# Layer norm and routing merged into one phase, expert weights loaded at its start and split by VectorE alone

## The chip, the cores and the metric

The kernel runs on one core of a Trainium2 chip. The metric is the device time of one execution in microseconds (us). TensorE (PE), VectorE (DVE), ScalarE (ACT), GpSimd (POOL) and SyncE (SP) each run their own instruction stream and meet through semaphores. The kernel is written in blocks ("phases"): each gives every engine a piece of program, and a barrier of all engines stands between two phases.

## The reference

Two transformer layers on x of shape (4, 512, 256), that is 2048 tokens of width 256, all float32. Each layer is an attention and a mixture of experts, each on a layer norm of x and added to x. The two mixtures, which this change concerns, are:

```
# layer 0: 8 experts, w_router (256, 8), w_fc (8, 256, 256), w_proj (8, 256, 256)
top_vals, top_idx = top_k(x @ w_router, 2);  probs = softmax(top_vals)
out = sum over the two chosen e of probs_e * (square(relu(x @ w_fc[e])) @ w_proj[e])

# layer 1: 16 experts, gate_w (256, 16), w1 and w3 (16, 256, 176), w2 (16, 176, 256)
probs = softmax(x @ gate_w);  topk_w, topk_i = top_k(probs, 2);  topk_w /= sum(topk_w)
out = sum over the two chosen e of topk_w_e * ((silu(x @ w1[e]) * (x @ w3[e])) @ w2[e])
```

## The kernel before

Tokens stand in 16 tiles of 128 rows, four tiles to a batch, four batches. x stays in SBUF (`all_x`). Since a product of two float32 numbers is made of reduced-precision products, every matmul operand is a pair: a high part, made by a cast on ScalarE, and a low part, original minus high, made by a subtraction on VectorE. `split_matmul` (L50, L51, L52) makes three matmuls of it. Casting and subtracting a weight is called splitting here; it is done in place, in pieces of four experts.

For each mixture the phases are:

- **Layer norm** (`layernorm_phase`, class `LayerNorm`). VectorE makes statistics of a batch (L157, L161, L165), ScalarE the root (L189), VectorE scale and offset (L171, L174), ScalarE the normalised rows `xn` (L197), TensorE turns them (L213, eight transposes a batch), ScalarE casts the high parts (L204), VectorE subtracts the low parts (L183). SP loads the router's weight (L897) and stores each batch of `xn` to `token_rows` in HBM (L233); it waits for these stores to land before the phase closes.
- **Routing** (`route_phase`). SP first loads the expert weights: "up" (w_fc, or w1 and w3; L903) and "down" (L907). GpSimd fills constant tables (L1001 to L1010). TensorE makes the logits, six matmuls of 512 tokens a batch; ScalarE copies them (L1066) and TensorE turns them back, four transposes a batch (L1030). VectorE then takes them up (L1108 in layer 0, L1110 in layer 1), finds the two largest, marks the choices (L1126, L1128), and waits for TensorE's ranks and counts (L1037 to L1041). From these come the slot of each choice (L1142 to L1157), one-hot tables (L1159 to L1165), TensorE's product of those (L1049), the places (L1169 to L1173) and the experts of each slot (L1174 to L1184). Then GpSimd gathers the rows of the first four slots from `token_rows` (L932).
- **Splits of the up weights**, in the same phase: 2 pieces in layer 0 (128x2048 each), 4 in layer 1 (128x2816 each). ScalarE casts (L1060) the first half of the pieces after the exponential and the rest after the marks. GpSimd subtracts the first half (L1014), VectorE the rest (L1098) as the last thing of the phase.
- **Experts** (`experts_phase`), which first splits the down weights (L1350, L1381), and what follows it; the change leaves these as they are.

Nothing is reordered by a scheduler: each engine's order is that of the program text, and what an instruction waits for is its semaphores. DMAs that SP issues share one queue in the order of issue; the gathers are issued by GpSimd.

Tiles are named by layer and phase: `l0mr_` and `l1mr_` are routing, `l0f_` and `l1f_` live through the mixture, `l1w_xnT` is the turned, normalised x, `l1f_up_lo` holds the up weights as loaded and then their low parts.

## Time and profile before

| | us |
|---|---|
| median of 3 runs | 1547.89 (1546.54 to 1548.91) |
| the profiled execution, its own time | 1549.57 |
| its span, first to last instruction | 1547.8 |
| layer 0: layer norm phase, from | 758.17 |
| layer 0: routing phase, from | 777.50 |
| layer 0: experts phase, from | 821.46 |
| layer 1: layer norm phase, from | 1312.65 |
| layer 1: routing phase, from | 1331.97 |
| layer 1: experts phase, from | 1388.83 |

Over the span TensorE is busy 82%, VectorE 68%, ScalarE 57%, GpSimd 36%; the granted TensorE clock averages 0.919. Layer norm and routing are 63.3 us of layer 0 and 76.2 us of layer 1, 9% of the span together, and TensorE is mostly idle in them. A timeline row reads: start in us, busy us, engine, line, operation, tile written <- tiles read, shape, and how many instructions it merges; in brackets the idle time before it and what released it. An instruction's busy time includes a time in which it had started and was held up.

### The profile page before, as it was taken

To read this page: it belongs to the slowest core of one execution; us is meant where nothing else is said; L and a number is where in the kernel's file an instruction comes from. 1 tells how busy PE (TensorE), PEld (TensorE's weight loads), DVE (VectorE), ACT (ScalarE), POOL (GpSimd) and SP (SyncE) were. 2 spreads that over 40 slices of the span, in tenths; PEclk is the share of its full clock that TensorE was granted. 3 is DMA by queue.
4 is the path that set the end of the run, shared out by engine and by line. 5 is a ranking of instruction groups with operands and counts; after the bars stand their busy time and mean duration, and the time that the engine had idled before them with its cause. 6 is when DMAs were issued, how large, how long until landed. Compare 5 with 4: busy or idle time off the path is not lost. (4 is left out here: it accounts for less than half of the span.)

```text
span 1547.8 us, 28755 instructions
## 1 busy us (share of the span) xinstructions
PE 1264.3 (82%) x8658; PEld 1106.9 (72%) x8659; DVE 1047.6 (68%) x2721; ACT 881.5 (57%) x2306; POOL 559.7 (36%) x814
## 2 busy tenths in 40 slices
PE   4799999999999999999646883778888887418993
PEld 3798989999998989898525772656666666207882
DVE  6576767767676767767565446578888885595444
ACT  5455655555555656556424553577877874435551
POOL 4122222323131332312015770264454452055772
PEclk9899999999999999999757996979999999658996
DMA  4000000000000000000133333855455400722336
GB/s 133 1 22 1 21 1 21 0 20 0 0 20 0 20 0 20 0 1 1 44 119 100 103 101 112 215 77 70 59 65 60 54 0 1 239 57 68 102 102 201
DMA packets 73275, 86.39 MB, mean 56 GB/s; under 512 B 6992, under 2 KB 65792, under 8 KB 73216
## 3 DMA queue, kind: packets, MB, share of 16 engines
q1 hardware_dynamic: 64000, 60.49, 17.3%
q0 software_dynamic: 9216, 25.18, 5.4%
q8 instruction: 30, 0.49, 0.1%
q14 instruction: 29, 0.24, 0.1%
HBM read 61.52 MB, written 24.12 MB: 55 GB/s over the span
## 5 line engine op out<-in xcount | busy, mean ns | idle before, releaser
L462 POOL TENSOR_TENSOR l0a_probs<-l0a_probs,a_inverse 128x128 f32<-128x128 f32 x64 | 25.6, 400 | 513.8 <-DVE a_inverse L769 513.8
L671 ACT ACTIVATE l0a_probs<-a_score,a_shift 128x128 f32<-128x128 f32 (+3 forms) x256 | 134.0, 526 | 69.6 <-DVE a_shift L764 63.4
L1819 ACT ACTIVATE a_probs<-a_score,a_shift 128x128 f32<-128x128 f32 (+3 forms) x256 | 134.3, 534 | 26.5 <-DVE a_shift L1891 25.4
L1908 DVE TENSOR_TENSOR a_pT_lo<-a_turn,a_pT_hi 128x384 fp32r<-128x384 f32 (+1 forms) x192 | 113.9, 595 | 47.3 <-ACT a_pT_hi L1830 47.3
L759 DVE CUSTOM_DVE_ANT_0 a_score<-a_score,l0c_causal_row 128x128 f32<-128x128 f32 (+3 forms) x256 | 123.3, 502 | 4.6 <-PE a_score L52 2.1
L777 DVE TENSOR_TENSOR a_pT_lo<-a_turn,a_pT_hi 128x384 fp32r<-128x384 f32 (+1 forms) x192 | 114.8, 598 | 13.8 <-ACT a_pT_hi L681 12.4
L681 ACT CAST a_pT_hi<-a_turn 128x384 fp32r<-128x384 f32 (+1 forms) x192 | 97.2, 511 | 43.6 <-PE a_turn L552 42.8
L1830 ACT CAST a_pT_hi<-a_turn 128x384 fp32r<-128x384 f32 (+1 forms) x192 | 93.4, 529 | 38.6 <-PE a_turn L1735 38.6
L1891 DVE TENSOR_REDUCE a_shift<-a_score 128x1 f32<-128x128 f32 (+3 forms) x256 | 111.7, 478 | 4.3 <-PE a_score L1727 4.3
L1735 PE MATMUL a_turn<-all_ident,a_probs 128*128 128x128 f32 x640 | 105.5, 282 | 5.8 <-POOL a_probs L1701 5.0
L1701 POOL TENSOR_SCALAR a_probs<-a_probs,a_inverse 128x256 f32<-128x256 f32 (+2 forms) x192 | 109.6, 587 | 0.0
L464 POOL TENSOR_SCALAR l0a_probs<-l0a_probs,a_inverse 128x256 f32<-128x256 f32 (+2 forms) x192 | 109.2, 586 | 0.0
L552 PE MATMUL a_turn<-l0c_to_order,l0a_probs 128*128 128x128 f32 x640 | 102.7, 275 | 5.5 <-POOL l0a_probs L464 5.5
L1726 PE MATMUL a_score<-l_ks,l_qs 128*128 (+4 forms) x256 | 73.2, 314 | 31.8 <-ACT a_probs L1819 23.7
L732 DVE SCALAR_TENSOR_TENSOR a_qT_lo<-a_proj,a_bias_all,a_qT_hi 128x256 fp32r<-128x256 f32 x128 | 56.1, 479 | 60.7 <-ACT a_qT_hi L655 60.7
L50 PE MATMUL a_score<-a_kT_hi,a_qT_hi 128*128 128x128 f32 (+3 forms) x256 | 94.3, 368 | 1.8 <-DVE a_qT_lo L732 1.8
L552 PEld LDWEIGHTS a_turn<-l0c_to_order,l0a_probs 128*128 128x128 f32 x640 | 79.8, 141 | 21.3 <-POOL l0a_probs L464 6.2
L655 ACT ACTIVATE a_qT_hi<-a_proj,a_bias_all 128x256 fp32r<-128x256 f32 x128 | 53.7, 471 | 69.3 <-PE a_proj L52 69.3
L1743 PE MATMUL a_out<-a_pT_hi,a_both_parts 128*128 128x512 f32 (+3 forms) x256 | 80.5, 325 | 9.5 <-DVE a_oT_lo L1897 9.1
L50 PE MATMUL a_out<-a_pT_hi,a_v_hi 128*128 128x512 f32 (+3 forms) x256 | 80.3, 314 | 4.6 <-DVE a_pT_lo L777 4.5
L50 PE MATMUL a_proj<-a_wv_hi,l_xnT_hi 128*128 128x256 f32 x256 | 77.9, 304 | 7.5 <-DVE a_kT_lo L732 6.8
L51 PE MATMUL a_score<-a_kT_lo,a_qT_hi 128*128 128x128 f32 (+3 forms) x256 | 83.1, 325 | 0.0
(381 smaller groups left out, 4552.0 us busy)
## 6 DMA issues: line engine op xcount, KB each, us to landing
l_qs<-qk_parts SPq DMA_DIRECT2D x56, 128.0 KB, 4.8
l_ks<-qk_parts SPq DMA_DIRECT2D x56, 128.0 KB, 8.6
qk_parts<-p_parts SPq DMA_DIRECT2D x16, 384.0 KB, 3.5
l1f_up_lo<-in_L_ffn_w_dram SPq DMA_DIRECT2D x4, 1408.0 KB, 11.8
token_rows<-ln_xn SPq DMA_DIRECT2D x8, 512.0 KB, 2.9
l1f_up_lo<-choice_outs SPq DMA_DIRECT2D x8, 512.0 KB, 7.4
all_x<-in_L_attn_x_dram SPq DMA_DIRECT2D x4, 512.0 KB, 5.5
l0a_w_raw<-in_L_attn_Wk_dram SPq DMA_DIRECT2D x8, 256.0 KB, 2.7
```

What stands on the lines that cost most here:

```text
L50: pe.matmul(out, sh, mh, start=start, stop=False)
L464: last = pool.tensor_scalar(rows, rows, by, 1.0, ALU.mult, ALU.mult)
L552: last = pe.transpose(turn_bank[group % 2][:, col:col + P], probs[u % 2][:, TRI[i] + k * P:TRI[i] + (k + 1) * P], to_order[:, :])
L671: last = act.activation(probs[u % 2][:, TRI[i]:TRI[i] + (i + 1) * P], score_bank[bank][:, col:col + (i + 1) * P], ACT.Exp, bias=shift[:, u ...
L681: act.copy(pT[0][:, at:at + width], turn_bank[group % 2][:, 0:width]).then_inc(turn_high, 1)
L759: last = dve.tensor_tensor_reduce(out=rows, in0=rows, in1=causal_row[:, SEQ - (i + 1) * P:], scale=1.0, scalar=LOWEST, op0=ALU.add, op1=AL ...
L777: dve.tensor_tensor(pT[1][:, at:at + width], turn_bank[group % 2][:, 0:width], f32(pT[0][:, at:at + width]), ALU.subtract).then_inc(turn_r ...
L1701: last = pool.tensor_scalar(rows, rows, by, 1.0, ALU.mult, ALU.mult)
L1735: last = pe.transpose(turn_bank[group][:, col:col + P], probs[v % 4][:, TRI[i] + k * P:TRI[i] + (k + 1) * P], ident[:, :])
L1819: last = act.activation(probs[u % 4][:, TRI[i]:TRI[i] + (i + 1) * P], score_bank[bank][:, col:col + (i + 1) * P], ACT.Exp, bias=shift[:, u ...
L1891: last = dve.reduce_max(shift[:, u % 4, c:c + 1], score_bank[bank][:, col:col + (i + 1) * P], AX.X, negate=True)
L1908: dve.tensor_tensor(pT[v % 2][1][:, at:at + width], turn_bank[group][:, 0:width], f32(pT[v % 2][0][:, at:at + width]), ALU.subtract).then_ ...
```

## The change

In both layers the layer norm before the mixture moves into `route_phase`; `layernorm_phase` is left for the first norm only. There is one barrier less, and the two parts are interleaved by hand:

- **SP** issues the router's load, then all expert loads, and only then the four stores of the normalised rows. The phase has no wait of SP's for the stores; instead GpSimd waits for them before the gathers and VectorE before `tile_hit`, since `xn` shares its memory with the one-hot tables `row_hit` and `marks`. The small tiles `logits_T`, `hit` and `picked` share another piece of memory.
- **TensorE** makes the logits of batch 0 ahead of turning batch 3, and turns the logits back between the batches. Two PSUM banks hold the logits of the four batches where there were four.
- **ScalarE** casts the router before the first root. It waits for the up weights after the high parts of batch 3, casts the first piece there, and copies the logits of batches 1 to 3 after it. The rest of the first half follows, ahead of the exponential; the other pieces follow the exponential.
- **VectorE** subtracts every piece: the first half after the low parts and ahead of the logits, one piece ahead of the wait for the counts, and what is left ahead of the wait for the product of the tables. In layer 0 that is one, one and none, in layer 1 two, one and one.
- **GpSimd** subtracts none.

```diff
 def route_phase(...)
+        xn = m.sb("xn", [P, BATCH, BT, DM])
+        spare = xn[:, :, :, :].rearrange("p b t d -> p (b t d)")
-        row_words = m.sb("row_words", [P, CHOICES * P // 2])
+        row_words = spare[:, 0:CHOICES * P // 2]
-        made_bank = [m.ps(f"made{b}") for b in range(BATCH)]
+        made_bank = [m.ps(f"made{b}") for b in range(2)]
...
         def _(sp):
+            loads.start_router(sp, router_dram)
             loads.start(sp, ups, down)
+            for b in range(BATCH):
+                sp.wait_ge(norm.xn_ready, norm.batches + b + 1)
+                sp.dma_start(rows_dram[...], xn[:, b, :, :]).then_inc(rows_stored, 16)
...
         def _(pool):
-            for n, (high, low) in enumerate(pieces[:EARLY]):
-                pool.wait_ge(up_done, n + 1)
-                pool.tensor_tensor(low, f32(low), f32(high), ALU.subtract).then_inc(up_split, 1)
+            pool.wait_ge(rows_stored, 16 * BATCH)
             pool.wait_ge(places_ready, 1)
...
         def _(pe):
+            norm.turn(pe, 0)
+            norm.turn(pe, 1)
+            norm.turn(pe, 2)
+            pe.wait_ge(router_split, 1)
+            logits_of(0)
+            norm.turn(pe, 3)
+            logits_of(1)
+            logits_turned(0)
+            logits_of(2)
+            logits_turned(1)
+            logits_of(3)
+            logits_turned(2)
+            logits_turned(3)
...
         def _(act):
+            act.wait_ge(loads.up_loaded, loads.up_count)
+            high_pieces(pieces[:1])
+            for b in range(1, BATCH):
+                copy_logits(b)
+            high_pieces(pieces[1:EARLY])
             act.wait_ge(shifted, 1)
...
         def _(dve):
+            low_pieces(pieces[:EARLY], 0)
...
+            low_pieces(pieces[EARLY:EARLY + 1], EARLY)
             dve.wait_ge(counted, 1)
...
+            dve.wait_ge(rows_stored, 16 * BATCH)
             dve.tensor_tensor(tile_hit[:, :, :], ...)
...
+            low_pieces(pieces[EARLY + 1:], EARLY + 1)
             dve.wait_ge(table_ready, 1)
...
-            low_pieces(pieces[EARLY:], EARLY)
```

ScalarE in layer 1, from the last high parts to the marks, in the kernel before (`l1w_up_hi` is a cast of a piece of up weights, `l1mr_logits_T` a copy of logits):

```order
L204 CAST l1w_xnT_hi<-ln_turned 128x512 x6
L219 UNCONDITIONAL_BRANCH
L1053 UNCONDITIONAL_BRANCH
L1056 CAST l1mr_router_hi<-l1f_router 128x32
L1066 COPY l1mr_logits_T<-l1mr_made 16x512 x4
L1069 ACT_TABLE_LOAD
L1069 ACTIVATE l1mr_probs<-l1mr_probs 128x256
L1060 CAST l1w_up_hi<-l1f_up_lo 128x2816 x2
L1074 ACTIVATE l1mr_marks<-l1mr_tile_hit,l1mr_row_code 128x32x48
```

and the same engine and place in the changed kernel, where the copies of logits go to `l1mr_scratch` and the marks to `l1mr_xn`:

```order
L1079 COPY l1mr_scratch<-l1mr_made 16x512
L204 CAST l1w_xnT_hi<-l1mr_table_bank 128x512
L204 CAST l1w_xnT_hi<-l1mr_turned 128x512
L1073 CAST l1w_up_hi<-l1f_up_lo 128x2816
L1079 COPY l1mr_scratch<-l1mr_made 16x512 x3
L1073 CAST l1w_up_hi<-l1f_up_lo 128x2816
L1101 ACT_TABLE_LOAD
L1101 ACTIVATE l1mr_probs<-l1mr_probs 128x256
L1073 CAST l1w_up_hi<-l1f_up_lo 128x2816 x2
L1105 ACTIVATE l1mr_xn<-l1mr_tile_hit,l1mr_row_code 128x32x48
```

The first cast of up weights, and with it the wait for their load, now stands ahead of three of the four copies of logits.

VectorE in layer 1, from the marks of the choices to the first step on the counts, in the kernel before:

```order
L1128 TENSOR_TENSOR l1mr_hits_bf<-l1mr_hit 128x256
L1130 TENSOR_TENSOR l1mr_stat<-l1mr_top 128x16
L1131 RECIPROCAL l1mr_stat<-l1mr_stat 128x16
L1133 TENSOR_TENSOR l1f_share<-l1mr_top,l1mr_stat 128x16 x2
L1142 TENSOR_TENSOR l1mr_square<-l1mr_count_bank,l1mr_full 128x256
```

and in the changed kernel:

```order
L1170 TENSOR_TENSOR l1mr_hits_bf<-l1mr_scratch 128x256
L1172 TENSOR_TENSOR l1mr_stat<-l1mr_top 128x16
L1173 RECIPROCAL l1mr_stat<-l1mr_stat 128x16
L1175 TENSOR_TENSOR l1f_share<-l1mr_top,l1mr_stat 128x16 x2
L1128 TENSOR_TENSOR l1f_up_lo<-l1f_up_lo,l1w_up_hi 128x2816
L1185 TENSOR_TENSOR l1mr_square<-l1mr_count_bank,l1mr_full 128x256
```

A split (L1128) now stands between the shares and L1185, which waits for the counts.

VectorE in layer 1, the end of the routing phase in the kernel before:

```order
L1165 TENSOR_TENSOR l1mr_row_words<-l1mr_row_ids,l1mr_part_f 128x1024 x4
L1169 COPY l1mr_table<-l1mr_table_bank 128x96
L1170 SCALAR_TENSOR_TENSOR l1mr_put_f<-l1mr_table 128x48
L1171 SCALAR_TENSOR_TENSOR l1mr_put_f<-l1mr_table,l1mr_own_row 128x48
L1172 SCALAR_TENSOR_TENSOR l1f_put_at<-l1mr_put_f 128x48
L1173 TENSOR_SCALAR l1f_gather_at<-l1f_put_at 128x48
L1174 TENSOR_TENSOR l1mr_row_words<-l1mr_tile_ids,l1mr_tiles_to 128x768
L1176 TENSOR_REDUCE l1mr_expert_f<-l1mr_row_words 128x48
L1177 TENSOR_SCALAR l1mr_expert_f<-l1mr_expert_f 128x48
L1181 COPY l1mr_packed<-l1mr_expert_f 128x12
L1183 SCALAR_TENSOR_TENSOR l1mr_packed<-l1mr_expert_f,l1mr_packed 128x12 x5
L1184 CAST l1f_experts_of<-l1mr_packed 128x12
```

followed by two splits (L1098). In the changed kernel the rows around the table read:

```order
L1209 TENSOR_TENSOR l1mr_xn<-l1mr_row_ids,l1mr_part_f 128x1024 x4
L1128 TENSOR_TENSOR l1f_up_lo<-l1f_up_lo,l1w_up_hi 128x2816
L1214 COPY l1mr_table<-l1mr_table_bank 128x96
L1215 SCALAR_TENSOR_TENSOR l1mr_put_f<-l1mr_table 128x48
L1216 SCALAR_TENSOR_TENSOR l1mr_put_f<-l1mr_table,l1mr_own_row 128x48
```

One split stands ahead of the wait for the table, and none behind the packing of the experts.

## Rows read from the trace of the kernel before

**Rows 1.** Timeline of GpSimd, layer 1, routing (start, us, operation, idle before)

```profile
1354.54 12.19 POOL L1014 TENSOR_TENSOR l1f_up_lo<-l1f_up_lo,l1w_up_hi 128x2816 fp32r<-128x2816 f32 x2 [21.18 <-ACT l1w_up_hi L1060]
...
1382.35 0.95 POOL L932 DMA_INDIRECT l1f_rows<-token_rows,l1f_gather_at  x1 [0.30 <-issue]
1383.60 2.77 POOL L932 DMA_INDIRECT l1f_rows<-token_rows,l1f_gather_at  x1 [0.30 <-issue]
1388.83 0.56 POOL L1267 MEMSET l1me_h<- 128x256 f32 x2 [2.47 <-POOLq L940]
```

**Rows 2.** Timeline of VectorE, layer 1, routing

```profile
1333.39 0.42 DVE L1104 TENSOR_TENSOR l1mr_order<-l1mr_ids 128x256 f32<-128x256 f32 x1 [0.89 <-POOL l1mr_before L1010]
1342.26 0.42 DVE L1110 TENSOR_REDUCE l1mr_stat<-l1mr_logit_bank 128x16 f32<-128x256 f32 x1 [8.44 <-PE l1mr_logit_bank L1030]
...
1352.65 0.42 DVE L1142 TENSOR_TENSOR l1mr_square<-l1mr_count_bank,l1mr_full 128x256 f32<-128x256 f32 x1 [1.90 <-PE l1mr_count_bank L1041]
...
1354.68 6.01 DVE L1147 TENSOR_SCALAR l1mr_base<-l1mr_base 128x16 f32<-128x16 f32 x1
...
1377.85 0.26 DVE L1169 COPY l1mr_table<-l1mr_table_bank 128x96 f32<-128x96 f32 x1 [0.92 <-PE l1mr_table_bank L1049]
...
1382.47 6.08 DVE L1098 TENSOR_TENSOR l1f_up_lo<-l1f_up_lo,l1w_up_hi 128x2816 fp32r<-128x2816 f32 x2
```

**Rows 3.** Instructions on L1151, layer 1 (ns min/median/max, first and last start)

```profile
L1151 DVE TENSOR_TENSOR l1mr_picked<-l1mr_hit,l1mr_slots x2: 410/3118/5827, 1361.2 to 1366.9; 128x256 f32<-128x256 f32 x2
```

**Rows 4.** Timeline of VectorE, layer 0, routing

```profile
788.43 0.29 DVE L1108 COPY l0mr_probs<-l0mr_logit_bank 128x128 f32<-128x128 f32 x1 [9.27 <-PE l0mr_logit_bank L1030]
...
795.01 0.29 DVE L1142 TENSOR_TENSOR l0mr_square<-l0mr_count_bank,l0mr_full 128x128 f32<-128x128 f32 x1 [0.65 <-PE l0mr_count_bank L1041]
...
795.66 4.45 DVE L1144 TENSOR_TENSOR l0mr_square<-l0mr_order,l0mr_tiles_of 128x64 f32<-128x64 f32 x1
...
800.61 0.17 DVE L1147 TENSOR_SCALAR l0mr_base<-l0mr_base 128x8 f32<-128x8 f32 x1
```

**Rows 5.** Timeline of GpSimd, layer 0, routing

```profile
795.54 4.50 POOL L1014 TENSOR_TENSOR l0f_up_lo<-l0f_up_lo,l0f_up_hi 128x2048 fp32r<-128x2048 f32 x1 [16.64 <-ACT l0f_up_hi L1060]
...
815.32 2.65 POOL L932 DMA_INDIRECT l0f_rows<-token_rows,l0f_gather_at  x1 [0.30 <-issue]
...
821.80 0.56 POOL L1267 MEMSET l0me_h<- 128x256 f32 x2 [2.58 <-POOLq L940]
```

**Rows 6.** Timeline of SP, layer 1, layer norm and routing

```profile
1312.65 0.41 SPq L897 DMA_DIRECT2D l1f_router<-in_L_ffn_gate_w_dram  x1
...
1331.97 10.83 SPq L903 DMA_DIRECT2D l1f_up_lo<-in_L_ffn_w_dram  x4
```

**Rows 7.** Timeline of ScalarE, layer 1, routing

```profile
1335.34 0.57 ACT L1066 COPY l1mr_logits_T<-l1mr_made 16x512 f32<-16x512 f32 x1 [3.14 <-PE l1mr_made L52]
...
1351.92 4.98 ACT L1060 CAST l1w_up_hi<-l1f_up_lo 128x2816 fp32r<-128x2816 f32 x2 [8.32 <-DMA l1f_up_lo<-in_L_ffn_w_dram]
```

**Rows 8.** The page's DMA issues (number, KB each, us from issue to landing)

```profile
l1f_up_lo<-in_L_ffn_w_dram SPq DMA_DIRECT2D x4, 1408.0 KB, 11.8
token_rows<-ln_xn SPq DMA_DIRECT2D x8, 512.0 KB, 2.9
```

**Rows 9.** Timeline of TensorE: layer 0 last transposes, layer 1 router matmuls

```profile
773.95 1.94 PE L213 MATMUL ln_turned<-all_ident,ln_xn 128*128 128x128 f32 x8 [2.24 <-DVE l_xnT_lo L183]
...
1332.96 0.63 PE L51 MATMUL l1mr_made<-l1w_xnT_lo,l1mr_router_hi 128*16 128x512 f32 x1
1333.39 0.63 PE L52 MATMUL l1mr_made<-l1w_xnT_hi,l1mr_router_lo 128*16 128x512 f32 x1
...
1339.55 0.39 PE L51 MATMUL l1mr_made<-l1w_xnT_lo,l1mr_router_hi 128*16 128x512 f32 x1
1339.78 0.40 PE L52 MATMUL l1mr_made<-l1w_xnT_hi,l1mr_router_lo 128*16 128x512 f32 x1
```

**Rows 10.** Timeline of ScalarE, layer 0, first cast of up weights

```profile
793.57 1.88 ACT L1060 CAST l0f_up_hi<-l0f_up_lo 128x2048 fp32r<-128x2048 f32 x1
```

99 lines of the change are left out of this document (56 added, 43 removed).

## The prediction

> **What bounds the kernel now.** I read the page first (engine shares, the 40 slices, the chain), then the waits and the timeline of the two stretches that the change touches, engine by engine. The change leaves attention, the experts and the joins alone, so only two stretches matter: layer 0 from 758.2 us (layer norm starts) to 821.5 us (experts phase starts), and layer 1 from 1312.7 to 1388.8 us, as in the table above. Both are chains of short steps with barriers at both ends, in which VectorE does nearly everything after the logits; what counts is when each stretch ends. Four things are to be seen.
>
> First, VectorE is held up by GpSimd. In layer 1 GpSimd splits two pieces of expert weights in 12.19 us [rows 1]. In just that time VectorE's L1147, a tensor_scalar of 128x16, takes 6.01 us [rows 2] and one of the pair L1151 takes 5.83 us where the other takes 0.41 [rows 3]; in layer 0 the same L1147 takes 0.17 us. There L1144 takes 4.45 us [rows 4] beside one GpSimd split of 4.50 us [rows 5]. Second, VectorE waits long for the logits: in layer 1 L1110 starts at 1342.26 us after 8.44 us of nothing [rows 2]; in layer 0 it is 9.27 us [rows 4]. The 24 router matmuls start only when the whole layer norm phase has closed. Third, the up weights are issued at 1331.97 us [rows 6] and ScalarE can cast them at 1351.92 us, after 8.32 us of waiting for the DMA [rows 7]. Fourth, the tail: a gather's issue that takes 0.95 us alone takes 2.77 us when it meets VectorE's last splits [rows 1, 2], 2.65 us in layer 0 [rows 5], and the next phase starts only after the fourth.
>
> **Layer 1, step by step.** Times are of the trace before; what moves is given as a shift.
>
> (a) Logits. The four up loads (5.77 MB) took 1351.92 - 1331.97 = 19.95 us from first issue to ScalarE's start [rows 6, 7, 8]. Now they follow the router's load, issued at 1312.65 and 0.41 us long [rows 6], so they land at about 1313.1 + 20.0 = 1333.0. ScalarE now waits for them between the first and the second copy of the logits (first order excerpt), so they gate the rest: first cast 2.5 us (two take 4.98, [rows 7]) to 1335.5; copy 0.57 [rows 7] to 1336.1; four transposes (0.4) and the last six router matmuls on TensorE. These start 0.43 us apart at the clock's lower level (1.2 GHz) and 0.23 apart at the upper (2.4 GHz) [rows 9], so 2.6 or 1.4 us; then a copy and its hop 0.9, so 1340.0 or 1338.9. The second cast ends at 1342.5 or 1341.4, and VectorE's second split (half of 6.08 us, [rows 2]) at 1345.7 or 1344.5. With a memset and L1104's twin (0.42, [rows 2]; 0.6 with their hops) the logits are taken up at 1346.3 or 1345.2 where they were at 1342.26: +4.0 or +2.9. I take **+3.4**. Nothing hides this: the early splits stand ahead of the logits on VectorE.
>
> (b) The third split, 3.04 us, stands in the wait for the counts, which was 1.90 us long [rows 2]: **+1.1**. Its cast is ready: ScalarE follows the exponential with it at once, while VectorE still picks the experts.
>
> (c) The stalls go: 6.01 - 0.17 [rows 2, 4] and 5.83 - 0.41 [rows 3]: **-11.3**. GpSimd then has nothing but tables and gathers here.
>
> (d) The fourth split, 3.04 us, stands in the wait for the table, which was 0.92 us [rows 2]: **+2.1**.
>
> (e) The tail. The next phase came at 1388.83 [rows 1]. With the splits gone from there, the fourth gather takes 0.95 instead of 2.77 us [rows 1], which is -1.8; the phase's close came 2.47 us after it [rows 1], and in layer 0 GpSimd waited 2.58 us in the same place [rows 5] with VectorE long done, so that close is GpSimd's own and stays. VectorE's tail ended at 1382.47 + 6.08 = 1388.55, 0.28 us before the phase; now it ends with the packing, well ahead. I take **-2.0**.
>
> Sum of layer 1: +3.4 + 1.1 - 11.3 + 2.1 - 2.0 = **-6.7**.
>
> **Layer 0.** The up loads are 2.1 MB, issued 19 us earlier than before, and gate nothing. (a) ScalarE must now wait for the router's load and cast it before the table load for the square root; I add 0.25 us to the first normalisation (0.4 at most), and the first six router matmuls go between two sets of transposes that were waiting for VectorE, which pushes the last transposes (773.95 us, 1.94 long, [rows 9]) by 0.3 to 0.5. From their end, at 776.5, TensorE has three batches of six matmuls, 2.6 us each at the lower level, four sets of transposes (0.45) and the last copy with its hops (1.1): 786.6 at the lower level throughout, about 783 at the upper. Before, such matmuls began at the lower level and ended at the upper [rows 9], so I take 785.3, a little nearer the slow end, against 788.43 [rows 4]: **-3.1**. (b) The second split waits for ScalarE: its cast started at 793.57 after the exponential and takes 1.88 [rows 10]. Shifted by -3.1 it ends at 792.3, the split (2.2, as 2048 elements of the 2816 that took 3.04) at 794.7, and the count step starts then, where it started at 795.01 [rows 4]: net of (a) and (b) **-0.3**. (c) The stall: 4.45 us for 128x64, where 128x256 took 0.42: **-4.2**. (d) No piece is left for the table wait: **0**. (e) The third gather 0.95 instead of 2.65 [rows 5]: **-1.7**. Sum of layer 0: **-6.2**. What is late next in both layers is GpSimd's four gathers and the close of the phase.
>
> Both: **-12.9 us**. The profiled execution took 1549.57 us (span 1547.8), so this one would be at 1536.7; the median shown is 1547.89, 1.7 us less, hence **1535.0 us**.
>
> **Edits costed at nothing.** The stores of the normalised rows now stand behind all expert loads on SP's queue, and VectorE waits for them before tile_hit (their memory is used again), GpSimd before the gathers. The loads are 5.77 + 2.88 = 8.65 MB; at the 289 GB/s of (a) they end 29.9 us after 1313.1, at 1343, and 2.1 MB of stores at the same rate at 1350.3; at four unshared landings of 2.9 us [rows 8] in a row, at 1354.6. Tile_hit is due at 1362, so 7 us cover it. Sharing the scratch tiles adds no instruction. The tables of GpSimd now run under the statistics of the norm, where nobody waits for them.
>
> A rule speaks against term (e). The rows show gathers' issues stretched from 0.95 to 2.77 and 2.65 us beside VectorE's subtraction with both inputs in SBUF [rows 1, 2, 5]. The Trainium skill, page "SBUF — State Buffer", section "Who interferes with whom", says that such a tensor_tensor contends with a GpSimd instruction that reads SBUF, and infers that generating descriptors is not held up by it. The trace agrees with the first half by its 4.45 us beside 4.50 us; with the second it does not. By the rule (e) would give nothing and the sum would be -9.2, 1538.7 us; the measured rows decide for -12.9.
>
> **The rivals.**
> 1. *The forecast*, -11 to -15.7 with the clock levels of (a) in both layers: 1532.2 to 1536.9. Chance 0.66.
> 2. *The cover is thinner*: up loads land 2 to 4 us later than after 20 us because they now share the start of the phase with other work, or gathers gain nothing. Every us of a late load moves layer 1's logits by one: -6 to -10, 1538 to 1542. For it: (a) has no slack. Against it: same four loads, same queue, empty DMA engines. Chance 0.14.
> 3. *A faster front*: TensorE at the upper level through both norms, the logits of layer 0 up 2 us more, less waiting for casts: -15.7 to -18, 1530 to 1532. Chance 0.10.
> 4. *The stores are late*: if they land after 1362, VectorE stands at tile_hit. It decides from 7 us later than I reckon; at 6 us past that point 1541.0. Chance 0.04.
> 5. *The stalls are not GpSimd's*, say a delay in fetching code at that place: then (c) brings nothing, its 15.5 us are not won, and the splits are pure addition: +2.6, 1550.5, within what counts as the same. Against it: three stalls begin and end with GpSimd's splits. Chance 0.03.
> 6. *Slower*: the four up loads, now under the layer norm, run below 5.77 MB / 32.9 us = 175 GB/s instead of 289. Then ScalarE, blocked at that wait with the second logits copy behind it, holds TensorE and VectorE in layer 1 by more than 12.9 us. At 150 GB/s they take 38.5 us, 18.5 more: +5.6, 1553.5. Against it: layer norm touches no HBM until its stores, which queue behind. Chance 0.03.
>
> **How the numbers follow.** The likeliest is 1535.0. For 8 in 10 I take rival 1 whole and most of 2 and 3: 1531.0 to 1541.5. About 3.1 us, 0.2%, is what a measurement of this kernel can tell from no change. Faster by more: rivals 1 to 4, 0.93 (a little of 2 and 4 ends near no change); same 0.04; slower 0.03.
>
> **What would show it.** VectorE's twins of L1147, L1151 and L1144 at 0.17, 0.4 and 0.23 us; no GpSimd row on the up weights; ScalarE's first cast in layer 1 20 us after the first up load; the logits of layer 1 taken up some 3 to 4 us later in the stretch and of layer 0 some 3 us earlier; each third and fourth gather 0.95 us; the stretch of layer 0 57 us long (63.3 before) and that of layer 1 69.5 (76.2). A tile_hit with idle time before it, released by the store of the rows, would make it wrong, as would casts that wait longer than 20 us.

## The result and the profile after

| | before | changed kernel |
|---|---|---|
| median (lowest to highest) | 1547.22 (1545.62 to 1548.91), 4 runs | 1529.77 (1529.07 to 1531.81), 4 runs |
| ratio, 95% interval | 1 | 0.9889 [0.9873, 0.9905] |
| the profiled execution, its span | 1549.57, 1547.8 | 1530.43, 1528.7 |
| mean granted clock | 0.919 | 0.928 |

The change is 17.45 us faster, where 12.9 had been forecast; 1529.77 lies 5.2 us under the 1535.0 and outside the range. Measured once more on another chip (run e5 below) the ratio was 0.9912 [0.9890, 0.9934], which is 13.6 us of 1547.22, so about 15.5 us, the mean of the two, is the fairer figure. By e5 alone the time would lie inside the range.

The two stretches, in us from the start of each (the request of the router weights; it ends, as in the prediction, at SyncE's next request in layer 0 and at GpSimd's memset of h in layer 1):

| | before | change | shift | forecast shift |
|---|---|---|---|---|
| layer 0: logits taken up | 30.26 | 23.23 | -7.03 | -3.1 |
| layer 0: first step on the counts | 36.84 | 32.49 | -4.35 | -0.3 |
| layer 0: places ready | 53.92 | 45.32 | -8.60 | -4.5 |
| layer 0: end | 63.29 | 53.55 | -9.74 | -6.2 |
| layer 1: logits taken up | 29.61 | 33.84 | +4.23 | +3.4 |
| layer 1: first step on the counts | 40.00 | 45.24 | +5.24 | +4.5 |
| layer 1: places ready | 66.10 | 62.09 | -4.01 | -4.7 |
| layer 1: end | 76.18 | 70.28 | -5.90 | -6.7 |

The stretches give -15.6 us. The other 3.5 of the 19.1 us between the spans lie outside them, 2.3 of these ahead of layer 0's, in code that is the same. Over the fourteen profiles of this study that first part ends between 753.5 and 759.1 us, whatever the kernel, so the 2.3 us are within its chance.

TensorE in layer 0, timeline, the answer to [rows 9] (start, us, operation, in brackets the idle time before it):

```profile
767.46 1.09 PE L213 MATMUL l0mr_rank_bank<-all_ident,l0mr_xn 128*128 128x128 f32 x4 [1.39 <-DVE l_xnT_lo L183]
768.34 1.06 PE L213 MATMUL l0mr_count_bank<-all_ident,l0mr_xn 128*128 128x128 f32 x4
...
770.05 0.63 PE L52 MATMUL l0mr_made<-l_xnT_hi,l0mr_router_lo 128*8 128x512 f32 x1
770.48 0.63 PE L50 MATMUL l0mr_made<-l_xnT_hi,l0mr_router_hi 128*8 128x512 f32 x1
770.90 0.55 PE L51 MATMUL l0mr_made<-l_xnT_lo,l0mr_router_hi 128*8 128x512 f32 x1
771.29 0.40 PE L52 MATMUL l0mr_made<-l_xnT_hi,l0mr_router_lo 128*8 128x512 f32 x1
771.64 0.63 PE L213 MATMUL l0mr_table_bank<-all_ident,l0mr_xn 128*128 128x128 f32 x4
...
773.16 0.39 PE L52 MATMUL l0mr_made<-l_xnT_hi,l0mr_router_lo 128*8 128x512 f32 x1
773.39 0.40 PE L50 MATMUL l0mr_made<-l_xnT_hi,l0mr_router_hi 128*8 128x512 f32 x1
```

The turning of batch 3 begins 15.78 us into the stretch, exactly where it began before (773.95 - 758.17); the logits of batch 0 stand in what was a gap of 2.24 us. From 771.29 on a router matmul takes 0.40 us instead of 0.63, and the 18 that follow the turning of batch 3 stand 0.23 us apart instead of 0.43: the upper level. Before, 13 of the 24 had run at the lower one, until 783.6.

VectorE, timeline of layer 0 and layer 1, the answers to [rows 4] and [rows 2]:

```profile
779.09 0.29 DVE L1150 COPY l0mr_probs<-l0mr_logit_bank 128x128 f32<-128x128 f32 x1 [1.02 <-PE l0mr_logit_bank L1030]
...
786.14 2.29 DVE L1128 TENSOR_TENSOR l0f_up_lo<-l0f_up_lo,l0f_up_hi 128x2048 fp32r<-128x2048 f32 x1 [1.11 <-ACT l0f_up_hi L1073]
788.35 0.28 DVE L1185 TENSOR_TENSOR l0mr_square<-l0mr_count_bank,l0mr_full 128x128 f32<-128x128 f32 x1
...
788.99 0.22 DVE L1187 TENSOR_TENSOR l0mr_square<-l0mr_order,l0mr_tiles_of 128x64 f32<-128x64 f32 x1
...
1323.04 3.09 DVE L1128 TENSOR_TENSOR l1f_up_lo<-l1f_up_lo,l1w_up_hi 128x2816 fp32r<-128x2816 f32 x1 [5.14 <-ACT l1w_up_hi L1073]
1329.49 3.09 DVE L1128 TENSOR_TENSOR l1f_up_lo<-l1f_up_lo,l1w_up_hi 128x2816 fp32r<-128x2816 f32 x1 [3.35 <-ACT l1w_up_hi L1073]
...
1333.14 0.42 DVE L1152 TENSOR_REDUCE l1mr_stat<-l1mr_logit_bank 128x16 f32<-128x256 f32 x1
...
1341.54 3.08 DVE L1128 TENSOR_TENSOR l1f_up_lo<-l1f_up_lo,l1w_up_hi 128x2816 fp32r<-128x2816 f32 x1
1344.54 0.41 DVE L1185 TENSOR_TENSOR l1mr_square<-l1mr_count_bank,l1mr_full 128x256 f32<-128x256 f32 x1
...
1346.57 0.17 DVE L1190 TENSOR_SCALAR l1mr_base<-l1mr_base 128x16 f32<-128x16 f32 x1
...
1347.23 0.76 DVE L1194 TENSOR_TENSOR l1mr_scratch<-l1mr_scratch,l1mr_slots 128x256 f32<-128x256 f32 x2
...
1349.49 1.76 DVE L1203 TENSOR_TENSOR l1mr_tile_hit<-l1mr_tile_ids,l1mr_part_f 128x1536 bf16<-128x1536 bf16 x1
...
1357.51 3.08 DVE L1128 TENSOR_TENSOR l1f_up_lo<-l1f_up_lo,l1w_up_hi 128x2816 fp32r<-128x2816 f32 x1
1360.51 0.25 DVE L1214 COPY l1mr_table<-l1mr_table_bank 128x96 f32<-128x96 f32 x1
```

The stalls are gone: L1190, the twin of the 6.01 us, takes 0.17; the pair of L1194 0.76 together; L1187, the twin of the 4.45 us, 0.22. L1203 has no idle time before it, so the stores of the rows were covered. VectorE waits for ScalarE's casts ahead of both early splits, and the logits of layer 1 come only after them.

ScalarE's first cast and GpSimd's gathers in layer 1, timeline, the answers to [rows 7] and [rows 1]:

```profile
1320.47 2.54 ACT L1073 CAST l1w_up_hi<-l1f_up_lo 128x2816 fp32r<-128x2816 f32 x1 [3.42 <-DMA l1f_up_lo<-in_L_ffn_w_dram]
```

```profile
1362.43 1.09 POOL L922 DMA_INDIRECT l1f_rows<-token_rows,l1f_gather_at  x1 [61.74 <-DVE l1f_gather_at L1218]
1363.82 0.97 POOL L922 DMA_INDIRECT l1f_rows<-token_rows,l1f_gather_at  x1 [0.31 <-issue]
1365.10 0.95 POOL L922 DMA_INDIRECT l1f_rows<-token_rows,l1f_gather_at  x1 [0.30 <-issue]
1366.35 0.95 POOL L922 DMA_INDIRECT l1f_rows<-token_rows,l1f_gather_at  x1 [0.31 <-issue]
1369.58 0.56 POOL L1310 MEMSET l1me_h<- 128x256 f32 x2 [2.27 <-POOLq L930]
```

The cast starts 21.2 us into the stretch and the four gathers take 0.95 to 1.09 us each. TensorE, timeline of layer 1, waits with ScalarE, and from the second of its last six router matmuls on they start 0.37 to 0.43 us apart again:

```profile
1323.54 0.42 PE L1030 MATMUL l1mr_logit_bank<-all_ident,l1mr_scratch 16*128 16x16 f32 x4 [4.01 <-ACT l1mr_scratch L1079]
...
1324.92 0.63 PE L50 MATMUL l1mr_made<-l1w_xnT_hi,l1mr_router_hi 128*16 128x512 f32 x1
```

### The profile page after: what moved, and what is told of

It reads as the page before. It is cut to its first block and busy times, and to the rows that moved or that the text cites. A ratio compares the mean times of both kernels' runs of the same rounds, so it can differ in the third digit from the quotient of the medians.

```text
span 1528.7 us, 28711 instructions
## 1 busy us (share of the span) xinstructions
PE 1250.2 (82%) x8627; PEld 1100.5 (72%) x8659; DVE 1039.3 (68%) x2724; ACT 881.7 (58%) x2306; POOL 540.9 (35%) x811
## 3 DMA queue, kind: packets, MB, share of 16 engines
q1 hardware_dynamic: 64000, 60.49, 17.5%
## 5 line engine op out<-in xcount | busy, mean ns | idle before, releaser
L720 DVE TENSOR_TENSOR a_v_lo<-a_proj,a_v_hi 128x512 fp32r<-128x512 f32 x64 | 44.2, 691 | 56.9 <-ACT a_v_hi L645 56.9
```

## The experiments

All were run against the kernel before. What is open: why layer 0's logits came 3.9 us earlier than forecast; whether the stalls, the load and the tail are worth what the sum gave them; and what the change leaves undone. Two theories stood for layer 0. **Clock**: the logits of batch 0 fill TensorE's gap, so its clock rises earlier. **Order**: only the missing phase boundary counts.

| | ratio to before, 95% interval | median | layer 0 logits, end | layer 1 logits, end |
|---|---|---|---|---|
| e1 turning in order | 0.9919 [0.9897, 0.9941] | 1533.60 | 26.89, 57.22 | 32.68, 69.15 |
| e2 before, kept warm | 0.9992 [0.9977, 1.0006] | 1545.12 | 28.76, 61.74 | 29.80, 76.97 |
| e3 merging alone | 0.9930 [0.9907, 0.9953] | 1536.22 | 23.95, 56.88 | 23.27, 70.61 |
| e4 splits alone | 0.9943 [0.9920, 0.9966] | 1536.80 | 29.93, 60.11 | 30.05, 70.37 |
| e5 the change again | 0.9912 [0.9890, 0.9934] | 1533.10 | 23.24, 53.70 | 32.51, 69.01 |
| e6 last splits in the tail | 0.9882 [0.9861, 0.9903] | 1528.90 | 23.94, 52.62 | 32.21, 69.55 |
| e7 late loads | 1.0045 [1.0022, 1.0068] | 1555.23 | 30.93, 61.38 | 50.01, 86.40 |
| e8 logits first | 0.9849 [0.9831, 0.9867] | 1525.38 | 23.25, 52.43 | 24.09, 65.19 |
| e9 change, kept warm | 0.9875 [0.9852, 0.9899] | 1528.79 | 23.24, 53.61 | 32.06, 68.50 |
| e10 down casts early | 0.9862 [0.9836, 0.9887] | 1527.87 | 23.26, 53.63 | 34.66, 71.09 |
| e11 both | 0.9840 [0.9813, 0.9867] | 1521.22 | 23.25, 52.38 | 23.35, 64.33 |
| e12 first quarter early | 0.9846 [0.9827, 0.9865] | 1520.98 | 23.25, 52.41 | 23.89, 63.20 |

Medians of one kernel move by some microseconds between chips (change: 1529.8 and 1533.1), the stretches far less. The code behind layer 1's stretch lasts 157.4 to 159.8 us in twelve of the profiles, but 163.5 in e7 and 164.5 in e1. So a step is read from the stretches, and the ratio says whether the whole follows.

**e1, the turning in order.**

```diff
             norm.turn(pe, 2)
+            norm.turn(pe, 3)
             pe.wait_ge(router_split, 1)
             logits_of(0)
-            norm.turn(pe, 3)
             logits_of(1)
```

(ScalarE copies the logits of batch 0 behind batch 3's high parts, to fit.)

> The changed kernel, but TensorE turns batch 3 before the first logits are made (in the change, the logits of batch 0 stand between the turning of batches 2 and 3). No phase boundary comes back. In the change the turning of batch 3 begins 15.8 us into the phase of layer 0, which is also where it began before, so the 2.2 us ahead of it are a gap again. Clock theory (the logits of batch 0 in that gap keep TensorE busy, so that its granted clock is at the upper level from 15.2 us on): the gap leaves the clock at the lower level through the turning (0.97 us a half instead of 0.63) and some 13 of the 24 router matmuls (0.43 apart instead of 0.23), the logits of layer 0 are taken up at about 27 us instead of 23.2 and the kernel is 3.9 us slower than the change, 1533.7 (0.9912 of the kernel before). Order theory (only that the logits need not wait for a boundary counts; the clock rises at the same time whatever the order): logits at 23.9, 0.7 us slower, 1530.5. In layer 1 both say nothing moves, since VectorE there waits for the expert weights.

TensorE's timeline of this kernel, layer 0:

```profile
771.00 1.08 PE L213 MATMUL l0mr_table_bank<-all_ident,l0mr_xn 128*128 128x128 f32 x4 [2.24 <-DVE l_xnT_lo L183]
771.88 1.06 PE L213 MATMUL l0mr_turned<-all_ident,l0mr_xn 128*128 128x128 f32 x4
772.59 0.78 PE L50 MATMUL l0mr_made<-l_xnT_hi,l0mr_router_hi 128*8 128x512 f32 x1
...
775.30 0.63 PE L50 MATMUL l0mr_made<-l_xnT_hi,l0mr_router_hi 128*8 128x512 f32 x1
775.73 0.58 PE L51 MATMUL l0mr_made<-l_xnT_lo,l0mr_router_hi 128*8 128x512 f32 x1
776.15 0.40 PE L52 MATMUL l0mr_made<-l_xnT_hi,l0mr_router_lo 128*8 128x512 f32 x1
```

The gap of 2.24 us is back, batch 3 is turned at 15.8 us at the lower level, and the pitch goes to 0.23 us only at 776, after eight router matmuls. The logits come at 26.9 us, 3.65 later than in the change; layer 1 does not move. That is the clock theory's figure (about 27) and not the other's (23.9), though with eight matmuls at the lower level where some 13 were expected. The eight (0.20 each) and the slower turning (1.6 us instead of 1.0) make 2.2 of the 3.65; the other 1.4 is batch 0's own six matmuls, which had been done in the gap. So the fill pays twice.

**e2, the kernel before, kept warm.**

```diff
             for b in range(BATCH):
+                if warm is not None:
+                    for _i in range((24, 0, 4, 8)[b]):
+                        pe.transpose(warm[:, 0:P], ident[:, :], ident[:, :])
                 norm.turn(pe, b)
...
+            for _i in range(4):
+                pe.transpose(table_bank[:, 0:P], ident[:, :], ident[:, :])
             pe.wait_ge(router_split, 1)
```

> The kernel before, with transposes of the identity on TensorE in its idle time in both layers: 24 ahead of batch 0's turning, 4 ahead of batch 2's, 8 ahead of batch 3's, 4 ahead of the router matmuls. Their results go to a bank that nobody reads; nothing else is changed, and the phase boundary stays. Clock theory: the granted clock is at the upper level when the router matmuls begin, so 13 of them in layer 0 and 9 in layer 1 come 0.20 us closer together, and the turning of batch 3 saves 0.7 in each: 2.6 to 3.3 us in layer 0, 1.8 to 2.5 in layer 1, together 4.4 to 5.8 us faster than before, about 1542 (0.9967). Order theory: the clock does not answer to such work, or the router matmuls are not what the logits wait for; no change, or slower by up to 1 us where a transpose stands in the way.

In all nothing changed: the interval [0.9977, 1.0006] leaves out the clock theory's 0.9967 and holds the other's figure. But the other's reasons fail too, for the clock did answer and layer 0's logits came earlier. TensorE's timeline shows how:

```profile
772.41 1.22 PE L213 MATMUL ln_turned<-all_ident,ln_xn 128*128 128x128 f32 x8 [1.84 <-DVE l_xnT_lo L183]
775.57 0.80 PE L1027 MATMUL l0mr_table_bank<-all_ident 128*128 128x128 f32 x4 [1.94 <-PEq L219]
776.09 0.71 PE L50 MATMUL l0mr_made<-l_xnT_hi,l0mr_router_hi 128*8 128x512 f32 x1
776.60 0.63 PE L51 MATMUL l0mr_made<-l_xnT_lo,l0mr_router_hi 128*8 128x512 f32 x1
```

Batch 3 was turned at the upper level (1.22 us for what had taken 1.94), but the phase boundary is itself a gap of 1.94 us in which none of these transposes stands, and behind it the matmuls are 0.43 us apart again. Seven of them instead of 13 are in layer 0 (logits and end some 1.5 us earlier), eleven instead of ten in layer 1 (end 0.8 later). So filling the gaps of the norm did not carry the clock over the boundary; whether transposes behind batch 3's turning, up to the boundary, would have done so was not tried. The change takes the boundary away, and by e1 the gap ahead of batch 3 must be filled as well.

**e3 and e4, each half of the change alone.** e3 keeps the merged phase and gives the splits back to their old places:

```diff
+            for n, (high, low) in enumerate(pieces[:EARLY]):
+                pool.wait_ge(up_done, n + 1)
+                pool.tensor_tensor(low, f32(low), f32(high), ALU.subtract).then_inc(up_split, 1)
             pool.wait_ge(rows_stored, 16 * BATCH)
...
-            act.wait_ge(loads.up_loaded, loads.up_count)
-            high_pieces(pieces[:1])
             for b in range(1, BATCH):
                 copy_logits(b)
-            high_pieces(pieces[1:EARLY])
```

(and casts and VectorE's splits as in the kernel before). e4 is the kernel before with one move:

```diff
-            for n, (high, low) in enumerate(pieces[:EARLY]):
-                pool.wait_ge(up_done, n + 1)
-                pool.tensor_tensor(low, f32(low), f32(high), ALU.subtract).then_inc(up_split, 1)
...
+            low_pieces(pieces[:EARLY], 0)
             dve.wait_ge(table_ready, 1)
```

> One half of the change: layer norm and routing in one phase and the early loads, but the splits of the expert weights done as before (the first half cast after the exponential and split by GpSimd, the other half cast and split at the end of the phase). Theory that the gain is the sum of its terms: logits of layer 0 7.0 us earlier as in the change; in layer 1 ScalarE no longer waits for the weights between the logits, which are taken up at about 22.9 us of the phase instead of 33.8 in the change and 29.6 before, 6.7 earlier than before. The stalls (11.3 and 4.2 us) and the tails stay as before. Together 13.7 us faster than before, 1533.5 (0.9911), slower than the change by 3.7. If the stalls are not GpSimd's, the splits coming earlier changes nothing of them and the same number results; if instead the stalls grow because the splits now lie over longer instructions of VectorE, it is slower than that by up to 5 us.

> The other half of the change: the kernel before with its two phases, where GpSimd splits nothing; VectorE takes GpSimd's splits (two in layer 1, one in layer 0) just before it waits for the table. Stall theory (VectorE's and GpSimd's instructions hold each other up): the stalls go (11.3 us in layer 1, 4.2 in layer 0), VectorE has 6.2 and 2.3 us more to do, of which 0.9 and about 1 lie in its wait for the table: 6.0 and 2.9 us gained, 8.9 us faster than before, 1538.3 (0.9942). Rival (the stretched instructions are slow for a reason that stays): no stall goes, the splits are added, 6.6 us slower, 1553.8.

e4 met its figure: places 3.25 and 5.80 us earlier (2.9 and 6.0 expected), 0.9943. VectorE's timeline of e4 has the twin of the 6.01 us back at its short length, with nothing else changed ahead of it:

```profile
1347.22 0.17 DVE L1144 TENSOR_SCALAR l1mr_base<-l1mr_base 128x16 f32<-128x16 f32 x1
```

The stalls were GpSimd's. e3 gained 6.4 and 5.6 us in the stretches, 12.0 of the 13.7 expected. Its layer 0 had the logits 6.3 us earlier instead of 7.0 (see below at e6). Its layer 1 had the logits 6.3 us earlier and even 1.9 us of the stall as a gain, but the tail grew by 2.7, as two gathers met the splits instead of one. In it GpSimd splits earlier, and the stall has moved with it, to the instructions that now meet the split (VectorE's timeline of e3, layer 1, and GpSimd's):

```profile
1333.86 3.65 DVE L1166 CAST l1mr_top_id<-l1mr_top_at 128x32 f32<-128x32 uint32 x1
1337.54 6.62 DVE L1169 TENSOR_TENSOR l1mr_scratch<-l1mr_ids,l1mr_top_id 128x256 f32<-128x256 f32 x2
```

```profile
1331.34 12.19 POOL L1013 TENSOR_TENSOR l1f_up_lo<-l1f_up_lo,l1w_up_hi 128x2816 fp32r<-128x2816 f32 x2 [25.72 <-ACT l1w_up_hi L1076]
...
1365.78 3.82 POOL L922 DMA_INDIRECT l1f_rows<-token_rows,l1f_gather_at  x1 [0.30 <-issue]
1369.90 2.69 POOL L922 DMA_INDIRECT l1f_rows<-token_rows,l1f_gather_at  x1 [0.30 <-issue]
```

The twins of VectorE's two rows take 0.18 and 0.76 us in the change. The halves add up in layer 0 (6.4 + 3.2 = 9.6; the change 9.7) but not in layer 1 (5.6 + 5.8 = 11.4; the change 5.9 and 7.2): merging alone takes the logits at 23.3 us, the change only at 32.5 to 33.8, as it lets them wait for the weights. That is term (a) of layer 1 seen from the other side, and e8 acts on it.

**e5, the change again, and e6, the last splits back in the tail.** e5 has no edit. e6 against the change (layer 0's second split, layer 1's fourth):

```diff
-            low_pieces(pieces[EARLY:EARLY + 1], EARLY)
+            if mix.top_of_all:
+                low_pieces(pieces[EARLY:EARLY + 1], EARLY)
             dve.wait_ge(counted, 1)
...
-            low_pieces(pieces[EARLY + 1:], EARLY + 1)
             dve.wait_ge(table_ready, 1)
...
             dve.tensor_copy(to.experts_of[:, :], packed[:, :])
+            low_pieces(pieces[EARLY + (1 if mix.top_of_all else 0):], EARLY + (1 if mix.top_of_all else 0))
```

> The changed kernel once more, beside the kernels of this call, as their base and to see what of the trace repeats. Theory that the two phases carry the whole gain: they last 53.5 and 70.3 us again, the stretches outside them (the 755 us ahead, the 490 between, the 159 behind), whose code is the same, move by a microsecond or two either way and not to one side, and the ratio to the kernel before is 0.987 to 0.990. Rival (part of the 19 us between the two profiles is attention code that runs faster in the changed kernel): the 2.3 us ahead of the first phase and the 1.3 us between come back with the same sign.

> The changed kernel with its last split of each layer (layer 0's second, which it has in the wait for the counts, and layer 1's fourth, which it has in the wait for the table) moved back to the end of the phase, behind the experts of the tiles, where the gathers are prepared. Theory that a split of VectorE and the preparing of a gather by GpSimd stretch each other: the places come 2.7 us earlier in layer 0 and 2.0 in layer 1, and the ends of the phases, as one or two gathers last 2.7 us instead of 0.95, come 1.1 to 1.7 us later against the places: 0.5 to 2 us faster than the change together. Rival (they do not interfere, as the contention page of the Trainium skill would have it, section Who interferes with whom of SBUF — State Buffer, which takes descriptor generation not to be held up by such a split): the gathers stay at 0.95 us each, the tail costs nothing more, 4.7 us faster than the change.

e5: the stretches are back within 0.2 us in layer 0, and 1.3 shorter in layer 1, where the load was cast 20.4 us in instead of 21.2. The ratio, 0.9912, is a little over the 0.987 to 0.990 expected. Outside the stretches the part ahead is 0.5 us longer than before where it had been 2.3 shorter. The part between them is shorter once more, by 1.5 us (1.3), as the rival has it; but it lasts 489.3 to 492.8 us in the kernels with two phases (before, e2, e4) and 488.0 to 492.5 in the merged ones up to e9, so no gain of the change can be told there. e6: the places come 2.0 and 2.3 us earlier than in e5, the ends 1.1 earlier in layer 0 and 0.5 later in layer 1, 0.5 us in all. So the stretches are at the low end of the theory of mutual stretching. The ratio alone would speak for the rival: 0.9882 against e5's 0.9912 is 4.6 us, near its 4.7. But the intervals overlap, against the first run of the change (0.9889) it is 1.1 us, the trace's lead over e5 (2.2 us) is less than the 3.3 us by which its part ahead of layer 0 is shorter, and the gathers did not stay at 0.95 us, as the rival needs. GpSimd's timeline of e6, layer 1, and VectorE's:

```profile
1358.77 0.98 POOL L922 DMA_INDIRECT l1f_rows<-token_rows,l1f_gather_at  x1 [0.31 <-issue]
1360.05 3.81 POOL L922 DMA_INDIRECT l1f_rows<-token_rows,l1f_gather_at  x1 [0.30 <-issue]
1364.17 0.95 POOL L922 DMA_INDIRECT l1f_rows<-token_rows,l1f_gather_at  x1 [0.30 <-issue]
```

```profile
1359.96 3.08 DVE L1128 TENSOR_TENSOR l1f_up_lo<-l1f_up_lo,l1w_up_hi 128x2816 fp32r<-128x2816 f32 x1
```

One split of 3.08 us, one gather of 3.81 instead of 0.95: it pays 2.86 of the 3.08, as though it stood still until the split had ended, while the split lasts what it always lasts.

In layer 0 the places were to come 2.7 us earlier and came 2.0, since the logits came 0.7 us late (23.94), as in e3 (23.95). The front of e6 is that of the change, and nothing interrupts TensorE in it either, but there the level rises only within batch 3's turning (TensorE's timeline of e6, layer 0; 0.63 in the change):

```profile
771.23 1.06 PE L213 MATMUL l0mr_table_bank<-all_ident,l0mr_xn 128*128 128x128 f32 x4
```

So the moment of the rise moves from run to run, by up to 0.7 us of layer 0's logits; the 18 matmuls behind the turning are at the upper level in e3, e6 and the change alike.

**e7, late loads.**

```diff
             loads.start_router(sp, router_dram)
-            loads.start(sp, ups, down)
             for b in range(BATCH):
                 ...
                 sp.dma_start(rows_dram[b * SEQ:(b + 1) * SEQ, :].rearrange("(t p) d -> p t d", p=P), xn[:, b, :, :]).then_inc(rows_stored, 16)
+            loads.start(sp, ups, down)
```

> The changed kernel with the expert weights requested behind the four stores of the normalised rows instead of ahead of them. Theory that in layer 1 the up load sets when the logits are taken (ScalarE's first cast of it, 20.7 us after its first request, stands between the logits of batches 0 and 1, and two splits of VectorE ahead of all of them): the request moves from 0.5 to about 18 us into the phase, the cast to about 38, and layer 1 is 14 to 18 us slower than in the change; in layer 0, where the cast waits for nothing today, the up load then lands about 5 us after the cast's turn, 3 to 6 us slower. Together some 20 us slower than the change, 1550. Rival (the load is hidden and the splits of VectorE set the time): under 5 us slower.

In layer 1 the cast stands at 36.9 us, the logits at 50.0, the end 17.4 us later than in e5; layer 0 loses 7.7, all of it ahead of the logits and more than the 3 to 6 expected. 1555.23, slower than before by 0.45%. The merged phase needs its loads first of all; done with late loads it would have lost more than it gains.

**e8, logits first.** In layer 1 (the conditions that keep it to layer 1 are left out):

```diff
-            act.wait_ge(loads.up_loaded, loads.up_count)
-            high_pieces(pieces[:1])
             for b in range(1, BATCH):
                 copy_logits(b)
-            high_pieces(pieces[1:EARLY])
             act.wait_ge(shifted, 1)
             ...
-            high_pieces(pieces[EARLY:])
+            act.wait_ge(loads.up_loaded, loads.up_count)
+            high_pieces(pieces)
...
-            low_pieces(pieces[:EARLY], 0)
```

(VectorE splits one piece in the wait for the counts, one in that for the table, two at the end.) In layer 0 the second cast stands ahead of the exponential.

> The changed kernel with the expert weights kept out of the logits' way. In layer 1 ScalarE copies all logits and takes the exponential before it waits for the up weights, VectorE takes the logits without any split ahead of them and splits once in the wait for the counts, once in the wait for the table and twice at the end of the phase; in layer 0 the second cast stands ahead of the exponential. Theory that the two halves of the change are in each other's way in layer 1 (merging alone took the logits at 23.3 us of the phase, the change at 33.8): logits at 23.3, 10.5 us earlier; two splits at the end, 1.9 to 2.7 us later; in layer 0 the wait of 1.1 us for the cast goes. Together 9 us faster than the change, 1521 (0.983 of the kernel before). Rival (VectorE's splits are work on its path wherever they stand, and moving the two from ahead of the logits to the end only moves their 6.2 us, with gathers stretched to 3.8 us): 4 us faster, 1526.

The logits come at 24.1 us, the places 8.4 earlier than in e5, layer 0 is 1.3 shorter. But the phase of layer 1 ends only 3.8 us earlier. GpSimd's timeline of e8, layer 1:

```profile
1352.93 3.82 POOL L922 DMA_INDIRECT l1f_rows<-token_rows,l1f_gather_at  x1 [0.30 <-issue]
1357.06 2.70 POOL L922 DMA_INDIRECT l1f_rows<-token_rows,l1f_gather_at  x1 [0.30 <-issue]
```

Two gathers take 3.82 and 2.70 us, and the tail has gone from 8.2 to 12.8 us where 1.9 to 2.7 more were expected. The stretches gave 5.1 us, between theory and rival; the ratio, 0.9849, is 0.0040 to 0.0063 under the change's, 6 to 10 us. A split moved out of VectorE's path into the gathers is moved onto GpSimd's path.

**e9, the change, kept warm.**

```diff
+            warm(24)
             norm.turn(pe, 0)
             norm.turn(pe, 1)
+            warm(5)
             norm.turn(pe, 2)
```

(warm(n): n transposes of the identity into a bank that is not in use yet.)

> The changed kernel with transposes of the identity on TensorE where it idles ahead of its first work of the merged phase: 24 ahead of batch 0's turning and 5 ahead of batch 2's, into a bank that nobody reads. The two earlier runs on this (the change with the turning in order, the kernel before with such transposes) showed the clock fall back after each gap of some 2 us and rise again only after some microseconds of work without one. Clock theory: with both gaps ahead of batch 2 filled, TensorE works almost without a gap from the phase's start, and the clock is at the upper level before the first router matmul; 4 of them that stood 0.43 us apart come 0.20 closer, and the logits of layer 0 are taken up 0.8 to 2 us earlier than in the change (23.2 us into the phase); layer 1 stays, since it waits for the weights: 1 to 2 us faster than the change. Rival (the logits' end is set by the low parts of VectorE, which follow ScalarE's casts and not TensorE): no difference, or slower by up to 1 us where a transpose delays a turning.

TensorE's timeline of e9, layer 0:

```profile
769.41 0.40 PE L52 MATMUL l0mr_made<-l_xnT_hi,l0mr_router_lo 128*8 128x512 f32 x1
769.64 0.40 PE L50 MATMUL l0mr_made<-l_xnT_hi,l0mr_router_hi 128*8 128x512 f32 x1
...
772.07 0.63 PE L213 MATMUL l0mr_table_bank<-all_ident,l0mr_xn 128*128 128x128 f32 x4 [1.57 <-DVE l_xnT_lo L183]
```

The clock is at the upper level for the first router matmul and all after it, and the logits come at 23.24 us, as in the change. The rival was right: batch 3's turning still begins at 15.8 us, released by VectorE's low parts, and what TensorE saved ahead of it is a wait of 1.57 us. With this order of work layer 0's logits have no more to get from the clock. Its mean granted clock, 0.934, is the highest of the study and bought nothing in either stretch.

**e10, e11 and e12, past the change.** e10 moves ScalarE's casts of the down weights from the head of the experts' phase to the end of routing and puts VectorE's splits of them between the first tiles; e11 is e8 and e10 together; e12 adds layer 1's up load in two steps.

```diff
+            act.wait_ge(loads.down_loaded, 16 * 2)
+            for high, low in loads.down_pieces(held_in(xnT, DM)):
+                act.copy(high, f32(low)).then_inc(mix.down_done, 1)
...
+                if isinstance(s, int) and s <= 1:
+                    for n in range(each[s + 1], each[s + 2]):
+                        dve.wait_ge(down_done, n + 1)
+                        dve.tensor_tensor(pieces[n][1], f32(pieces[n][1]), f32(pieces[n][0]), ALU.subtract).then_inc(down_split, 1)
```

> A look past the change, at what its tail waits for next. In the changed kernel ScalarE casts the down weights at the start of the experts' phase (4 casts in layer 0, 8 in layer 1, 7.6 us) ahead of the first tile's cast, and the first up matmul stands 6.4 and 10.9 us into that phase. Here ScalarE casts them at the end of the routing phase, where it idles for 14 and 17 us, and VectorE splits them in the experts' phase between the steps of the first tiles instead of ahead of them. Theory that these casts and splits hold up the first tiles: first up matmul at about 2.5 us; the first product of the down weights still waits for all splits, some 2 us earlier in each layer: 4 to 6 us faster than the change. Rival (VectorE's 4.9 and 9.7 us of down splits are the bound wherever they stand): under 2 us.

> The version with the logits first (ScalarE copies all of layer 1's logits before the up weights' first cast, VectorE splits behind them) together with the early casts of the down weights. If the two gains add: 5 us of phase time from the one as its trace showed (its median said 8) and the 4 to 6 of the other, 9 to 11 us faster than the change, about 1520 where the change has 1530 to 1533, and the fastest kernel here. Rival (both put their work on VectorE into the same stretch, the end of the routing phase and the first tiles): the gain of the better one alone, 5 us.

> The version of the run before this (logits first, down casts early) with layer 1's up load in two steps: the first four experts' weights of all four blocks, with a semaphore of their own, then the other twelve's. ScalarE casts that quarter right behind its copy of the logits of batch 0, VectorE splits it while it still waits for the logits; the other three splits stand in the wait for the counts, in the wait for the table and at the end of the phase. Theory that in layer 1 only the late load kept a split out of VectorE's wait of 4.1 us for the logits, and that each split at the phase's end costs what it stretches the gathers by (2.9 us for one, 4.6 for two): the logits are taken up at 23.3 to 24 us as before, the end of the phase comes 1.8 us earlier, 1.0 to 2 us faster than the version before (0.984 of the kernel before), 0.983. Rival (eight smaller requests keep SyncE and the queue busy longer, so that the stores of the rows or the rest of the weights come late): as late as that, 1 to 3 us slower.

e10: ScalarE's first copy of a tile's output comes 10.3 us into the experts' phase of layer 0 (12.0 in e5) and 14.8 into that of layer 1 (17.2): 4.1 us, the low end of the theory; the first up matmul of layer 1 at 2.1 us. e11: the gains add, 1.3 + 4.7 us in the stretches and the same 4.1 behind them, 10.1 against e5; 1521.22, ratio 0.9840. e12: logits 0.5 us later, the end 1.1 earlier where 1.8 were expected (one stretched gather instead of two), 0.9846: not to be told from e11. Both are some 7 to 11 us faster than the change.

## Why the prediction was wrong

**Layer 0 (a), the step that failed.** It took 785.3 us for the logits, "a little nearer the slow end", on the ground that "such matmuls began at the lower level and ended at the upper", and a push of the last transposes of 0.3 to 0.5 us; -3.1. The runs gave -7.03 and -7.02. Two things were wrong in it.

- There is no push. The logits of batch 0 fit into the wait of 2.24 us, and batch 3 is turned 15.78 us in, as before; nor does the router's cast ahead of the root cost its 0.25 us, for batch 0 is turned 6.16 us in, as before.
- The level is the upper one from the end of batch 0's logits on, as nothing has interrupted TensorE since 767.46. So the turning took 1.0 us instead of 1.94, and the 18 matmuls behind it are 0.23 us apart. (In e3 and e6 it rose within the turning, and the shift was -6.3.)

In the prediction's own count the turning ended at 774.9 us and not at 776.5, and from there to the logits it was 6.5 us and not 8.8: 1.6 and 2.3 of the 3.9 us missed. Even the fast bound, "about 783" or 24.8 us into the stretch, was 1.6 us too late, for it kept the push and the slow turning. (The terms as written add up to 787.2 and 783.6, not to 786.6 and 783; the 6.5 us that "about 783" leaves behind the turning are what the trace has.) e1 shows that the fill is what raises the level: without it 2.2 us go to the clock. The other 1.4 of e1's 3.65 us are batch 0's matmuls, which the prediction had already taken out from behind the turning. The third rival named a faster front, at 0.10, but with the upper level through both norms; batches 0 to 2 of layer 0 are turned at the lower one in the change as before. The working put six matmuls into a wait of TensorE and costed them as a delay of what follows; it did not ask what the clock does once the wait is filled.

**Layer 0, the rest.** (b) held: counts 2.7 us later than (a) alone would have put them (2.8 in the prediction), with VectorE waiting 1.11 us for the cast. (c) -4.25 for -4.2. (e) -1.14 for -1.7: the third gather did fall from 2.65 to 0.95, but the first now begins 1.08 us after the step that makes its places, where it was 0.48; e3 has the same 1.04 in layer 1 and e4 the old 0.48, so it comes with the merging; why was not tried. (b) and (c) are the forecast's mechanism as well as its number.

**Layer 1** came out near the forecast in every term, not always by the forecast's parts. (a) +4.2 and, again, +2.9 for +3.4: the load took 21.2 and 20.4 us from the stretch's start, where 20.35 had been reckoned, and the last six matmuls, which the prediction left open between the levels, ran mostly at the lower level in the first (behind a wait of 4.01 us) and mostly at the upper in the second (behind 3.25). (b) +1.0 for +1.1. (c) -11.2 for -11.3 (from the first step on the counts to the first of the four on `row_ids`, 19.66 us before and 8.42 now). (d) +2.0 for +2.1 (from there to the copy of the table, 5.54 and 7.55). (e) -1.9 for -2.0, in part by luck: the fourth gather gave its 1.8 us and the close another 0.2, but the first gather began 0.56 us later after its places and took 1.09 us instead of 1.54, two terms that the sum does not have and that nearly cancel. e4 shows (c) on its own, e7 that (a) follows the load (16.5 us later a cast, 17.5 us later the logits), e6 that (d) and (e) nearly cancel.

**The sum.** Stretches: -15.6 and, in e5, -16.8, for -12.9. Layer 0's logits are 3.9 us of the miss; against it stand (e) of layer 0 (0.6) and, in the first run, layer 1's logits (0.8). The median's 17.45 holds another 2 us of chance, which e5's 13.6 to 14.7 us (its ratio and its medians) shows from the other side. The range was too narrow at its fast end: 1531.0 left out most of a rival whose bound was itself set too slow.

**The rule that spoke against (e).** The Trainium skill, page "SBUF — State Buffer", section "Who interferes with whom", infers that generating descriptors is not held up by a tensor_tensor of two SBUF inputs. The changed kernel's gathers of 0.95 us without such a split, and e6's 3.81 and e8's 3.82 and 2.70 us with it, decide against the inference for the gather's issue as a whole. Whether the issue is held while it reads its places out of SBUF or while it makes the descriptors, no trace here tells. The section's first half, that such a tensor_tensor contends with a GpSimd instruction that reads SBUF, agrees with L1144's 4.45 us and L1151's 5.83 beside GpSimd's splits (L1147, of 6.01 us, is a tensor_scalar and not such a pair); e4 takes that contention away and e3 moves it.
